# A depthwise convolution shared by four engines is shared by two

### What is the reference?

```python
xi = x @ w_in                                   # 96 -> 192 channels
xi = jax.lax.conv_general_dilated(xi, w_conv, (1, 1), 'SAME',
        feature_group_count=D_INNER, ...) + b_conv   # 3x3 depthwise, nine taps
xi = jax.nn.silu(xi)
xs = _cross_scan(xi)                            # four directions
...                                             # selective scan, merge, layernorm
return y @ w_out
```

### What does the change do?

ScalarE's side taps, their ring of buffers and GpSimd's adds go. TensorE computes three taps in group 0 and four in group 1, VectorE the remaining six and five, and the last VectorE tap releases tanh directly. The order of the tanh and silu passes changes too, and `tanh(1, 2)` moves one block forward. The arena grows by 11 elements.

```diff
-PETAPS = (2, 3)
-SIDETAPS, SIDERING = 2, 3
+PETAPS = (3, 4)
...
-        ARENA = 40649
+        ARENA = 40660
...
-        SILU_ORDER = [(0, 0), (0, 1), (1, 0), (0, 2), (1, 1), (0, 3), (1, 2), (1, 3)]
+        TANH_ORDER = [(0, 0), (0, 1), (0, 2), (1, 0), (0, 3), (1, 1), (1, 2), (1, 3)]
...
                 def tanh(g, q):
-                    act.wait_ge(conv_done, img * 8 + (4 * g + q + 1))
+                    act.wait_ge(dve_taps, img * 8 + (4 * g + q + 1))
...
-                TANH_AFTER = {}, {2: [(0, 0)], 4: [(0, 1)], 7: [(1, 0)], 8: [(0, 2)], 9: [(1, 1), (0, 3)]}
-                def side_taps(g, q):
-                    n = 4 * g + q
-                    act.wait_ge(in_read, img * 16 + (8 * g + SIDE_AFTER[q] + 1))
-                    if n >= SIDERING:
-                        act.wait_ge(conv_done, img * 8 + (n - SIDERING + 1))
-                    for k in range(SIDETAPS):
-                        t = 9 - SIDETAPS + k
-                        ac(side[0:C, n % SIDERING, k]..., tap_of(g, q, t),
-                           ACT.Copy, scale=wconv[0:C, g, t:t + 1]).then_inc(side_ready, 1)
+                TANH_AFTER = {}, {0: [(0, 0)], 1: [(0, 1)], 2: [(0, 2)], 5: [(1, 0)], 6: [(0, 3)], 8: [(1, 1)]}
...
+                        if o == 0 and b == 0:
+                            tanh(1, 2)
                         if o == 0 and b == 1:
-                            tanh(1, 2)
                             tanh(1, 3)
...
-                for n in range(8):
-                    pool.wait_ge(side_ready, img * 8 * SIDETAPS + SIDETAPS * (n + 1))
-                    for k in range(1, SIDETAPS):
-                        tt(side[0:C, n % SIDERING, 0], side[0:C, n % SIDERING, 0], side[0:C, n % SIDERING, k], ALU.add).then_inc(side_summed, 1)
-                        pool.wait_ge(side_summed, (img * 8 + n) * (SIDETAPS - 1) + k)
-                    pool.wait_ge(dve_taps, img * 8 + (n + 1))
-                    part = u[0:C, n * QUART:(n + 1) * QUART]
-                    tt(part, part, side[0:C, n % SIDERING, 0], ALU.add).then_inc(conv_done, 1)
...
                 def taps(g, q):
                     dve.wait_ge(taps_read, img * 16 + (8 * g + 2 * q + 2))
-                    for t in range(PETAPS[g], 9 - SIDETAPS):
+                    for t in range(PETAPS[g], 9):
...
-                SILU_AFTER = [(0, 0)], [(0, 1)], [(1, 0), (0, 2)], [(1, 1), (0, 3), (1, 2), (1, 3)]
+                SILU_AFTER = [(0, 0), (0, 1)], [(1, 0), (0, 2)], [(1, 1), (0, 3)], [(1, 2), (1, 3)]
```

More of the change, by code:

```diff
@@ L219, in build @@
         dtraw, expn, onep, den, aclip = (take(NC * R, ring_at + k * NC * R) for k in range(5))
-        side = take(SIDERING * SIDETAPS * QUART, ring_at0).rearrange("p (s k n) -> p s k n", s=SIDERING, k=SIDETAPS)
         ot = take(NBLK * C, gm_at)
@@ L302, in build @@
         in_ready, in_read = sem("in_ready"), sem("in_read")
-        taps_ready, taps_read, conv_done, tanh_done, silu_done = sem("taps_ready"), sem("taps_read"), sem("conv_done"), sem("tanh_done"), sem("silu_done")
-        side_ready, side_summed, dve_taps = sem("side_ready"), sem("side_summed"), sem("dve_taps")
+        taps_ready, taps_read, tanh_done, silu_done = sem("taps_ready"), sem("taps_read"), sem("tanh_done"), sem("silu_done")
+        dve_taps = sem("dve_taps")
         abs_ready, spe_ready, onep_ready, ln_ready = sem("abs_ready"), sem("spe_ready"), sem("onep_ready"), sem("ln_ready")
@@ L994, in tanh @@
                 def tanh(g, q):
-                    act.wait_ge(conv_done, img * 8 + (4 * g + q + 1))
+                    act.wait_ge(dve_taps, img * 8 + (4 * g + q + 1))
                     part = slice(g * L + q * QUART, g * L + (q + 1) * QUART)
                     ac(etmp[0:C, part], u[0:C, part], ACT.Tanh).then_inc(tanh_done, 1)
-                TANH_AFTER = {}, {2: [(0, 0)], 4: [(0, 1)], 7: [(1, 0)], 8: [(0, 2)], 9: [(1, 1), (0, 3)]}
-                SIDE_AFTER = [min(2 * q + 2, 7) for q in range(4)]
-                def side_taps(g, q):
-                    n = 4 * g + q
-                    act.wait_ge(in_read, img * 16 + (8 * g + SIDE_AFTER[q] + 1))
-                    if n >= SIDERING:
-                        act.wait_ge(conv_done, img * 8 + (n - SIDERING + 1))
-                    for k in range(SIDETAPS):
-                        t = 9 - SIDETAPS + k
-                        ac(side[0:C, n % SIDERING, k].rearrange("p (h w) -> p h w", w=W), tap_of(g, q, t),
-                           ACT.Copy, scale=wconv[0:C, g, t:t + 1]).then_inc(side_ready, 1)
+                TANH_AFTER = {}, {0: [(0, 0)], 1: [(0, 1)], 2: [(0, 2)], 5: [(1, 0)], 6: [(0, 3)], 8: [(1, 1)]}
                 for g in range(HALF):
@@ L1030, in _ @@
                             tanh(*part)
-                        if k - 1 in SIDE_AFTER:
-                            side_taps(g, SIDE_AFTER.index(k - 1))
                 for o in range(2):
@@ L1395, in taps @@
                         i = v.scalar_tensor_tensor(dst, src, wconv[0:C, g, t:t + 1], dst, ALU.mult, ALU.add)
-                        if t < 8 - SIDETAPS:
+                        if t < 8:
                             own(i)
@@ L1402, in silu @@
                 def silu(g, q):
-                    dve.wait_ge(tanh_done, img * 8 + (SILU_ORDER.index((g, q)) + 1))
+                    dve.wait_ge(tanh_done, img * 8 + (TANH_ORDER.index((g, q)) + 1))
                     part = slice(g * L + q * QUART, g * L + (q + 1) * QUART)
```

### Where does the old version spend its time?

One profiled execution on the slowest core, in us unless ns is written; L12 is line 12 of the kernel. 1 busy time (PEld: TensorE's weight loads), 2 busy tenths in 40 slices (PEclk: granted clock), 3 DMA queues, 4 the chain that ended last, 5 costly groups with the idle time before them and its releaser, 6 DMA issues.

```text
span 1522.6 us, 45839 instructions; the slowest of 8 cores (1486.5 to 1522.6 us)
## 1 busy us (share of the span) xinstructions
PE 1328.9 (87%) x19928; PEld 940.1 (62%) x19928; DVE 903.8 (59%) x1320; ACT 696.8 (46%) x1538; POOL 528.1 (35%) x697
## 2 busy tenths in 40 slices
PE   5899999378889997879989999992889999888897
PEld 5887863145556864447888778531555578554577
DVE  2512247967883358993453213499599623699654
ACT  2344307335664446654334441263466543466451
POOL 7000004624665205564220000065066630266541
PEclk9999959789999999999989997796899999899999
DMA  4000000001000000020000000000010000100001
GB/s 79 2 1 1 1 0 0 0 1 24 4 4 3 2 11 14 4 44 3 17 27 2 1 1 1 0 0 0 2 24 4 3 2 2 22 4 3 2 3 43
DMA packets 25733, 13.84 MB, mean 9 GB/s; under 512 B 24704, under 2 KB 25280, under 8 KB 25408
## 3 DMA queue, kind: packets, MB, share of 16 engines
q1 hardware_dynamic: 24336, 10.62, 3.5%
q10 hardware_dynamic: 1200, 0.30, 0.2%
HBM read 4.57 MB, written 3.15 MB: 5 GB/s over the span
## 4 chain that ended last, share of the span: by engine, by line
PE 71%; DVE 19%; issue 6%; ACT 1%; DMA 1%; DVEq 1%; ACTq 0%; SPq 0%; PEldq 0%
PE bank L896 9%; DVE arena L1395 9%; PE bank L660 6%; PE bank L648 6%; PE bank L879 5%; PE bank L839 4%; PE bank L804 4%; PE bank L731 4%; PE bank L825 4%; PE bank L743 3%; PE bank L777 3%; PE bank L529 3%; PE bank L628 3%; PE bank L673 3%; DVE r L1475 2%
## 5 line engine op out<-in xcount | busy, mean ns | idle before, releaser
L1475 DVE TENSOR_TENSOR r<-a,tri 128x768 f16<-128x768 f16 x256 | 217.3, 850 | 5.7 <-PE bank L804 5.7
L384 POOL TENSOR_TENSOR arena<-arena 128x384 f32<-128x384 f32 x128 | 142.8, 1116 | 151.1 <-ACT arena L1117 134.2
L1117 ACT ACTIVATE arena<-bank 128x384 f32<-128x384 f32 x256 | 126.3, 493 | 142.5 <-PE bank L804 142.3
L1223 POOL TENSOR_TENSOR arena<-wsuf,arena 128x96 f32<-128x96 f32 x256 | 122.7, 499 | 173.0 <-ACT wsuf L1091 173.0
L1223 POOL TENSOR_TENSOR arena<-ecum,arena 128x96 f32<-128x96 f32 x256 | 116.3, 478 | 129.4 <-PE bank L879 118.1
L1395 DVE SCALAR_TENSOR_TENSOR arena<-arena,wconv 96x1024 f32<-96x1024 f32 x72 | 147.5, 2057 | 18.7 <-ACT arena L1027 16.7
L804 PE MATMUL bank<-r,after 128*128 128x384 f16 x512 | 127.4, 331 | 32.7 <-DVE r L1475 31.3
L1524 DVE TENSOR_TENSOR arena<-arena,bank 96x512 f32<-96x512 f32 x64 | 63.7, 996 | 145.8 <-PE bank L896 145.8
L896 PE MATMUL bank<-arena 32*32 32x128 f32 x3072 | 139.7, 274 | 1.6 <-ACT arena L1148 1.6
L1051 ACT ACTIVATE arena<-arena 96x256 f32<-96x256 f32 x256 | 136.5, 535 | 2.6 <-DVEq L345 2.6
L1148 ACT ACTIVATE arena<-bank 96x512 f32<-96x512 f32 x128 | 75.7, 594 | 130.8 <-PE bank L879 130.8
(11 more groups left out here) (169 smaller groups left out, 2288.7 us busy)
## 6 DMA issues: line engine op xcount, KB each, us to landing
arena<-dec SPq DMA_DIRECT2D x4, 780.0 KB, 8.3
arena<-in_x SPq DMA_DIRECT2D x2, 1536.0 KB, 12.8
out<-arena SPq DMA_DIRECT2D x8, 384.0 KB, 2.9
cst<-in_consts SPq DMA_DIRECT2D x1, 483.0 KB, 6.9
wbc<-in_wbc SPq DMA_DIRECT2D x1, 192.0 KB, 5.8
arena<-in_W2T ACTq DMA_DIRECT2D x1, 144.0 KB, 7.9
arena<-in_W ACTq DMA_DIRECT2D x1, 144.0 KB, 14.4
w1t<-in_W1T SPq DMA_DIRECT2D x1, 144.0 KB, 14.6
```

What stands on the lines that cost most here:

```text
L384: return eng.tensor_tensor(mk[:, c % WRING].rearrange("p (r t) -> p r t", r=R), ee[:, c % WRING].rearrange("p (r t) -> p r t", r=R), gm3[: ...
L1223: return tt(own_rows(c), rc(weight)[:, c, :].rearrange("p (g r) -> p g r", g=HALF).unsqueeze(3).broadcast_to((128, HALF, RH, N)), tok3[:, ...
L1475: v.tensor_tensor(r16[:, c % 2].rearrange("p k (t r) -> p k t r", r=R), a16[:, :, R * c:R * c + R].unsqueeze(2).broadcast_to((128, 2, Q, R ...
```

### What were the times without the change?

| what | value |
|---|---|
| time, median of 3 runs | 1515.49 us (1514.88 to 1521.52) |
| the profiled execution's own time | 1524.41 us |
| its span, slowest core | 1522.6 us |
| PE / DVE / ACT / POOL busy | 1328.9 / 903.8 / 696.8 / 528.1 us |
| ended-last chain, share of PE / DVE | 71% / 19% |
| DVE L1395 (taps), two images | x72, 147.5 us busy |
| mean granted TensorE clock, slowest core | 0.929 |

### What happened to the run time?

New time over old: 0.9733, so faster.

The kernel went from 1515.18 us to 1475.63 us (medians of 4 runs each; 1472.53 to 1480.90 after). The ratio is 0.9733, with a 95% interval of 0.9694 to 0.9772. The forecast was 1475 us. The profiled executions of two experiments, the one with adds on another buffer and the one with the old split of taps, are longer than their medians, so only instruction durations, single stretches and stage lengths are read from those two.

The account below looks back on a forecast made before the run. The prediction took VectorE to bound the kernel where the change acts. Per image -21 + 1.7 - 1 = -20.3 us, two images -41 us, so 1515.5 - 41 = 1475 us, range 1464 to 1488.

Parts of the forecast that it names:

- a count: VectorE's convolution work, per image: excess of 31.4 us, or 16 instructions longer by 1.97 us, matching GpSimd's 16 adds.
- VectorE's stretch: VectorE's taps and silu passes, per image: 66.5 us instead of 87.5, so 21 us less.
- the later first tap: Start of VectorE's taps, per image: two more TensorE matmuls ahead move the first tap by 1.7 us.
- The stretch behind: Behind the convolution, per image: TensorE idles less, so fewer half-clock matmuls, about 1 us less.
- A step that was off: TensorE's convolution, first image: 13.9 us of added tap matmuls move its end from near 276 to near 290 us.
- the 305 forecast: First image: VectorE's convolution work was to end near 305 us, after TensorE's end near 290.
- The rival that would have made the kernel slower: VectorE's taps stay at 2.06 us mean, eight more cost 16.5 us an image: 1548 us; chance of slower 0.02.

### Why was the prediction right?

**The main cause is that GpSimd's adds no longer shut VectorE out.** In the kernel before, GpSimd did 16 adds of 96x1024 in each image while VectorE, which sets the pace there, ran its taps and silu passes. Eight add ScalarE's two side taps together, 3.25 us each; the other eight add their sum to `u`. These are the latter, in the second image:

```profile
L1213 POOL TENSOR_TENSOR arena<-arena 96x1024 f32<-96x1024 f32 x8 | 25.8, 3226 | 30.9 <-DVE arena L1395 30.9
```

Sixteen VectorE instructions an image took about 3.3 us instead of 1.3. The forecast read this from a count: the time above 1.29 us a tap and 1.21 us a silu pass was worth 16 instructions longer by 1.97 us, and there were 16 adds. The runs confirm it from both sides. The old kernel with the adds alone left out, so that tanh waits for VectorE's last tap and not for an add, took 1453.26 us against 1519.86 for the old kernel run beside it. The changed kernel with 16 adds an image on a buffer of no use to anyone took 1538.86 us against 1475.63. Its longest tap went from 1282 ns to 3433. As no other engine waits for these adds or reads what they write, neither the waits through GpSimd nor a shared tile can be the cause.

**The sum, an image.** From VectorE's last small copy ahead of the convolution to its first add with `dtb` behind it, the old kernel took 123.4 us in the first image. Leaving out the adds shortens this to 90.1 us, by 33.3 us: 30.8 of it is VectorE's taps and silu passes, the rest the projections behind them. Moving ScalarE's two side taps to TensorE and VectorE gives 12.6 us of that back, for the changed kernel takes 102.7 us. What stays is 20.7 us, about 41.4 for both images, where 40.6 was forecast and the medians moved by 39.6. The two large terms fell where they were put: VectorE's stretch -21.4 us (forecast -21), the later first tap +1.7 (+1.7). The stretch behind gave -1.0 on the core read here (-1), but nothing where it had already taken 26.1 us before, which was so in nine of sixteen cases (eight cores, two images). That this small term came out on the core read is partly luck.

**A step that was off, without effect on the sum.** TensorE's convolution was to end near 290 us: 13.9 us of new work behind an end near 276. It ended at 295.4 us in a stage that began 2.6 us later than in the trace before, so at 292.8 counted as in that trace. What was wrong is the starting point. TensorE's last taps of the kernel before are

```profile
272.20 7.97 PE L705 MATMUL bank<-arena,diag 128*96 128x512 f32 x18 [1.12 <-ACT arena L1021]
```

so its convolution ended at 280.2 us and not near 276. With 13.9 us more, that gives 294.1, and TensorE was 1.3 us earlier. A new wait in the changed kernel did not make it late, as two old ones of 1.2 and 1.1 us had gone:

```profile
258.69 2.74 PE L690 MATMUL bank<-xT,wins 128*96 128x512 f32 x6
263.43 3.67 PE L702 MATMUL bank<-arena,diag 128*96 128x512 f32 x8 [2.00 <-ACT arena L1003]
```

ScalarE was held there by a table load and the first tanh (1.28 and 1.06 us) ahead of the block that TensorE needed. This used up what TensorE was ahead of VectorE, and VectorE waited 0.17 us for it. Group 1 then cost TensorE 8.6 us a quarter and VectorE 8.7, so VectorE kept the pace, but narrowly. It ended its last silu at 307.3 us, 304.7 counted as in the trace before, against the 305 forecast.

**The rival that would have made the kernel slower** said that long taps belong to the taps themselves, so that eight more an image would cost 16.5 us, 1548 us in all. It is out: every one of the changed kernel's 88 taps takes between 1274 and 1282 ns.

**Other rivals.** ScalarE's side taps do no harm to VectorE: with them kept and the adds gone, all 72 taps stay within 1282 ns. The new order of tanh and silu is worth nothing measurable: with the old one the changed kernel took 1473.82 us against 1475.63. The share given to TensorE does matter: with two and three taps again the changed kernel took 1499.33 us. VectorE's stretch is then 10.2 us longer an image, so it was right to take it as the limit.

**What kind of collision it is.** Two-input VectorE instructions and GpSimd adds ran almost one after the other: an add alone takes 2.34 us, a tap 1.28, and where they met, each took about 3.3. GpSimd fills, which only write, at the same places as the adds that read, left every tap at 1.28 us and the kernel at 1475.63 us. The Trainium skill says so in "SBUF — State Buffer", section "Who interferes with whom": a VectorE instruction with two inputs in SBUF contends with a GpSimd instruction that reads SBUF, but not with one that only writes it. Both halves agree with the runs, 3433 ns at most beside adds and 1283 beside fills. The Trainium skill's "SBUF — State Buffer", section "Summary: rules for kernel authors", says that of two such instructions the second to issue is blocked until the first has finished. The trace nearly agrees where both started at 263.58 us: the add kept its 2.34 us, and the tap took 3.43, 0.2 us less than the two one after the other.

### What carries over to other kernels?

When some instructions of one line are two or three times as long as its median, count them and compare with the count of GpSimd's reading instructions in the same stretch; if they match, price GpSimd's help as time taken from VectorE, here 1.97 us of VectorE for an add of 2.34 us. An engine that helps the limiting one has to be judged by what it takes from it: giving TensorE one tap more of each of 16 blocks an image cost 1.7 us of the stage, as the first VectorE tap starts later, and 16 adds on GpSimd cost 33 us of it. GpSimd fills, which only write, could stay where they are.

### What was not expected?

Fills on GpSimd cost nothing measurable beside VectorE's taps: 32 of 1.80 us in an execution moved neither a tap nor the median. And the old kernel without its adds ran at 1453.26 us, 22 us under the changed one. That kernel leaves a sum out, so it is no candidate, but it shows that ScalarE's two taps were a gain that the adds behind them more than ate up.
